# A graph-network kernel whose gather table is cut into 6 blocks of 128 rows and a rest of 16 rows instead of 7 blocks of 112

**Trace summary.** The page is one execution under the profiler, slowest core; times in us unless marked ns, Lnnn a source line. Parts: engine busy times, 40 slices in busy tenths (PEclk is TensorE's granted clock), DMA queues, the critical chain, the costliest instruction groups (busy, mean ns, idle before and its releaser), DMA issues.

```text
span 9622.1 us, 208480 instructions
## 1 busy us (share of the span) xinstructions
PE 8789.0 (91%) x72187; PEld 6327.8 (66%) x72191; DVE 7010.4 (73%) x13550; ACT 3702.5 (38%) x10806; POOL 4954.2 (51%) x4703
## 2 busy tenths in 40 slices
PE   1599999999976999997699999998999998999998
PEld 0366666666524975976477777776777776777776
DVE  2488899999742123122378777777999998999998
ACT  5245444444320002000144444444555554555554
POOL 0588788788750000000175555544777663777662
PEclk9999999999955987987689888888999998999998
DMA  8633333333218864967732222222222221222221
GB/s 303 234 92 101 115 105 105 104 104 103 71 58 338 326 240 185 345 239 283 270 65 65 64 64 64 64 64 47 54 54 53 53 54 42 53 54 54 53 54 36
DMA packets 869111, 1162.86 MB, mean 121 GB/s; under 512 B 269846, under 2 KB 751298, under 8 KB 868118
## 3 DMA queue, kind: packets, MB, share of 16 engines
q1 hardware_dynamic: 674612, 1078.18, 33.9%
q0 software_dynamic: 150336, 28.94, 3.7%
q10 hardware_dynamic: 43426, 45.70, 1.5%
HBM read 1018.14 MB, written 133.22 MB: 120 GB/s over the span
## 4 chain that ended last, share of the span: by engine, by line
PE 66%; DVE 17%; issue 7%; DMA 5%; SPq 4%; ACT 1%; DVEq 0%; ACTq 0%
PE ps L830 16%; PE ps L711 14%; PE ps L909 9%; PE ps L700 6%; DMA arena<-adj 5%; PE ps L788 4%; PE ps L847 3%; SPq L576 3%; DVE arena L1995 3%; DVE dinv L1995 3%; PE ps L720 2%; DVE dinv L1457 2%; DVE invdeg L1457 2%; PE ps L983 2%; PE ps L795 2%
## 5 line engine op out<-in xcount | busy, mean ns | idle before, releaser
L657 POOL DMA_INDIRECT arena<-tab,x_all x3030 | 2939.7, 970 | 3700.1 <-DMA tab<-stage 2239.4
L675 POOL DMA_INDIRECT adj<-acc x1616 | 1960.8, 1213 | 560.2 <-issue 471.5
L909 PE MATMUL ps<-arena 128*128 128x192 bf16 (+1 forms) x16464 | 1167.9, 234 | 172.0 <-DMA arena<-adj 171.3
L909 PEld LDWEIGHTS ps<-arena 128*128 128x128 bf16 x16464 | 1118.2, 103 | 229.8 <-DMA arena<-adj 198.7
L711 PE MATMUL ps<-dinv,acc 112*128 112x384 bf16 x6363 | 1163.8, 342 | 44.0 <-DVE acc L1485 43.5
L1105 ACT ACTIVATE wide<-ps,not_all 128x256 bf16<-128x256 f32 x1616 | 741.0, 485 | 1197.3 <-PE ps L795 1197.3
L711 PE MATMUL ps<-invdeg,acc 112*128 112x384 bf16 x6363 | 1173.7, 344 | 2.8 <-issue 2.8
L1277 ACT ACTIVATE arena<-w_iota,rel 128x128 f32<-128x128 f32 x3232 | 988.8, 388 | 13.1
L711 PEld LDWEIGHTS ps<-dinv,acc 112*128 112x128 bf16 x6363 | 642.1, 104 | 523.7 <-issue 182.3
L711 PEld LDWEIGHTS ps<-invdeg,acc 112*128 112x128 bf16 x6363 | 645.0, 105 | 492.4 <-issue 155.4
L1621 DVE TENSOR_TENSOR arena<-hot_a,threes 128x1024 bf16<-128x1024 bf16 x606 | 738.4, 1218 | 0.0
(11 more groups left out here) (314 smaller groups left out, 14116.1 us busy)
## 6 DMA issues: line engine op xcount, KB each, us to landing
arena<-adj SPq DMA_DIRECT2D x588, 896.0 KB, 6.9
x_all<-src_parts SPq DMA_DIRECT2D x606, 192.0 KB
arena<-rels SPq DMA_DIRECT2D x202, 512.0 KB
arena<-tab SPq DMA_DIRECT2D x1616, 64.0 KB
adj<-zero SPq DMA_DIRECT2D x28, 3136.0 KB, 27.5
arena<-rT SPq DMA_DIRECT2D x404, 128.0 KB
arena<-tab,x_all POOLq DMA_INDIRECT x3030
adj<-acc POOLq DMA_INDIRECT x1616
```

The costliest lines, as they stand in the source:

```text
L657: pool.indirect_dma_start(G[b][:, u, :], None, TABLE[PHASES[p]], bass.IndirectOffsetOnAxis(ap=idx[:, t:t + 1], axis=0)).then_inc(gathered[ ...
L675: pool.indirect_dma_start(adj_cells, bass.IndirectOffsetOnAxis(ap=pair[:, t, 0:1], axis=0), pair16[:, t, 2:3], None).then_inc(celled[g], 16)
L909: last = mm(ps[:, 2 * par + u // 2, u % 2 * W:(u % 2 + 1) * W], ring[i][:, s, u * P:(u + 1) * P], rows[:, j * SC + s, :, :].rearrange("p k ...
```

**Timings so far.**

- time before, median of 3: 9585.77 us (9583.65 to 9609.09)
- profiled execution: 9624.08 us, span 9622.1 us
- mean granted TensorE clock: 0.915
- busy: PE, PEld: 8789.0 us (91%), 6327.8 us (66%)
- busy: DVE, ACT, POOL: 7010.4 us (73%), 3702.5 us (38%), 4954.2 us (51%)
- chain that ended last: PE 66%, DVE 17%, issue 7%, DMA 5%, SPq 4%
- of it, the products of L711: 14%
- L711, first and last start: 4766.6 us, 9548.6 us

**Reference program.**

```python
# 6250 nodes with 16 features, 206250 edges sorted by dst
x = _layernorm(x + _L0_gnn_ref(...))
x = _layernorm(x + _L1_gnn_ref(...))
# layer 2: maximum over the incoming edges
msg = inputs[src] * timestamp
h = jax.ops.segment_max(msg, dst, num_segments=inputs.shape[0])
...
# layer 3, two repeats: a 16x16 matrix per edge
for _ in range(NREPEATS):
    xj = hx[edge_src]
    m = jnp.einsum('ei,eio->eo', xj, W)
    agg = jax.ops.segment_sum(m, edge_dst, num_segments=n_nodes)
    ...
```

**Change tried.** The table lies on 128 partitions in 6 blocks, which hold 768 of the 784 rows. The last 16 rows go into a seventh block three times, at partitions 0, 32 and 64. After the cut into pieces, two copies on VectorE put the second and third piece of those rows beside the first, so that one product over 96 partitions takes all three. A batch has 6 x 3 + 1 = 19 products. VectorE still makes 7 one-hot blocks per batch; the node numbers of the seventh repeat every 32 partitions. The opening of a pass has three more DMAs for the rest and the two copies, and the seventh block is zeroed once.

```diff
--- before.py
+++ after.py
@@ -67,7 +67,10 @@
 STRIPS = 4
 SE = HE // STRIPS
 BL = 7
-BLANES = NB8 // BL
+BLANES = P
+LAST = BL - 1
+LEFT = NB8 - LAST * BLANES
+STACKED = 3 * 32
 SETS = 4
 BITS = 22
 BIG = 3.0e38
@@ -278,7 +281,8 @@
         ends = nc.dram_tensor("ends", [1, 1 + NP], fp32).ap()
         norms = nc.dram_tensor("norms", [2, NP], fp32).ap()
         src_parts = nc.dram_tensor("src_parts", [T // HT, 2, GC], f16).ap()
-        tab_blocks = tab16.rearrange("(b l a) f -> l b (a f)", b=BL, a=A8)
+        tab_blocks = tab16[0:LAST * BLANES * A8, :].rearrange("(b l a) f -> l b (a f)", b=LAST, a=A8)
+        tab_left = tab16[LAST * BLANES * A8:NB8 * A8, :].rearrange("(l a) f -> l (a f)", a=A8)
         dst_tiles = a["dst_r"].rearrange("o (t e) -> (o t) e", e=P)
         adj = nc.dram_tensor("adj", [NG * P * NS, QG], bf16).ap()
         adj_cells = adj.rearrange("s q -> (s q)").unsqueeze(1)
@@ -316,6 +320,7 @@
         parts_in = [sem(f"parts_in{i}") for i in range(SL)]
         x8_in = sem("x8_in")
         x8_cut = sem("x8_cut")
+        left_open = sem("left_open")
         hot8_made, picked, selected, turned, copied = [{p: sem(f"{x}{p}") for p in range(7, NPASS)}
                                                        for x in ("hot8_made", "picked", "selected", "turned", "copied")]
         pe_go = sem("pe_go")
@@ -366,7 +371,7 @@
 
         LIN0, KEYS, SETUP = 3, 15, 49
         PARTED = 9
-        BIAS_CUT = 13
+        BIAS_CUT = 14
 
         def tables(n):
 
@@ -562,7 +567,11 @@
                 load_edges(0, 0)
                 load_edges(1, 1)
                 sp.wait_ge(tbl_out, tables(p - 5))
-                sp.dma_start(x8_whole, tab_blocks).then_inc(x8_in, 16)
+                sp.dma_start(x8_whole[:, 0:LAST, :], tab_blocks).then_inc(x8_in, 16)
+                if p == 7:
+                    sp.wait_ge(left_open, 1)
+                for i in range(3):
+                    sp.dma_start(x8_whole[32 * i:32 * i + LEFT, LAST, :], tab_left).then_inc(x8_in, 16)
                 for j in range(SL, AHEAD + 5):
                     load_parts(j)
                 for k in range(2, NB):
@@ -706,10 +715,11 @@
                 pe.wait_ge(hot8_made[p], j + 1)
                 pe.wait_ge(selected[p], j)
                 pe.sem_inc(pe_go, 1)
-                for b in range(BL):
+                for b in range(LAST):
                     for i in range(3):
-                        last = mm(picked_rows, x8[:, b, i, :], hot8[j % 2][:, b, :],
-                                  start=b == i == 0, stop=b == BL - 1 and i == 2)
+                        mm(picked_rows, x8[:, b, i, :], hot8[j % 2][:, b, :], start=b == i == 0, stop=False)
+                last = mm(picked_rows, x8[0:STACKED, LAST, 0, :], hot8[j % 2][0:STACKED, LAST, :],
+                          start=False, stop=True)
                 last.then_inc(picked[p], 1)
 
             def turn8(p, j):
@@ -723,7 +733,7 @@
 
             def open_gather(p):
 
-                pe.wait_ge(x8_cut, 4 * (p - 6))
+                pe.wait_ge(x8_cut, 6 * (p - 6))
                 gather8(p, 0)
                 for j in range(AHEAD):
                     gather8(p, j + 1)
@@ -1299,9 +1309,9 @@
 
             def cut8(p):
 
-                act.wait_ge(x8_in, 16 * (p - 6))
+                act.wait_ge(x8_in, 64 * (p - 6))
                 act_fn(x8[:, :, 0, :], x8_whole, ACT.Copy).then_inc(x8_cut, 1)
-                act.wait_ge(x8_cut, 4 * (p - 7) + 2)
+                act.wait_ge(x8_cut, 6 * (p - 7) + 2)
                 act_fn(x8[:, :, 1, :], x8_rest, ACT.Copy).then_inc(x8_cut, 1)
                 for j in range(AHEAD):
                     copy8(p, j)
@@ -1447,6 +1457,8 @@
                 elif G == 9:
                     cut_by(12)
                     stt(bias3, bias_piece, is_row[:, 2:3], bias3, ALU.mult, ALU.add).then_inc(bias_cut, 1)
+                    dve.wait_ge(parted, PARTED)
+                    ts(lane_b[:, LAST:BL], strip_row[:, :], float(LAST * BLANES), None, ALU.add).then_inc(bias_cut, 1)
 
             def hot_rows(p, j):
 
@@ -1476,13 +1488,18 @@
             def open_select(p):
 
                 dve.wait_ge(parted, PARTED)
+                dve.wait_ge(bias_cut, BIAS_CUT)
                 hot_rows(p, 0)
-                at = 4 * (p - 7)
-                dve.wait_ge(x8_in, 16 * (p - 6))
+                at = 6 * (p - 7)
+                dve.wait_ge(x8_in, 64 * (p - 6))
                 dve.wait_ge(x8_cut, at + 1)
                 tt(x8_rest, x8_whole, x8[:, :, 0, :], ALU.subtract).then_inc(x8_cut, 1)
                 dve.wait_ge(x8_cut, at + 3)
                 tt(x8[:, :, 2, :], x8_rest, x8[:, :, 1, :], ALU.subtract).then_inc(x8_cut, 1)
+                dve.wait_ge(x8_cut, at + 4)
+                for i in (1, 2):
+                    nc.vector.tensor_copy(x8[32 * i:32 * i + 32, LAST, 0, :], x8[32 * i:32 * i + 32, LAST, i, :]
+                                          ).then_inc(x8_cut, 1)
                 hot_rows(p, 1)
                 for j in range(AHEAD + 1):
                     select8(p, j)
@@ -1911,6 +1928,7 @@
                 tt(node_sums[:, g, j, :], node_sums[:, g, j, :], ps[:, 1, 0:16], ALU.add).then_inc(joined_up, 1)
 
             dve.wait_ge(consts_in, 16 * CONSTS)
+            nc.vector.memset(x8_whole[:, LAST, :], 0.0).then_inc(left_open, 1)
             dve.wait_ge(acc_packed, 16 * GR)
             packed_two("N6", 1, t_pk, acc_pk, dinv_pk, ALU.mult)
             for c in range(2):
```

**Estimate beforehand.** The prediction took TensorE's products to bound pass 7 and VectorE's instructions passes 8 and 9. From 9585.8 us it took 76 us for pass 7 and added 6 us for the openings: 9516 us, range 9490 to 9565 us.

**After the run.** Change in run time: -1.2%.

The changed kernel takes 9479.9 us (median of 4, 9470.3 to 9484.8), beside 9590.4 us for the kernel before (9583.7 to 9609.1): ratio 0.988, 95% interval 0.986 to 0.990. That is 110.5 us less. The range given was 9490 to 9565 us.

What follows compares the result with a forecast made beforehand.

Steps and rivals of the forecast that it cites:

- pass 7 is where most of the gain lies, and TensorE bounds it: Pass 7: its time is that of TensorE's products, TensorE being busy 699.87 of 700 us; VectorE does not take over.
- 0.335 us off a full-clock batch of 7.94 us: Pass 7 batch: 21 products take 3.52 us at full clock, 0.168 us each, so two fewer save 0.335 us.
- the gain of pass 7 at 76 us: Pass 7: 0.376 us saved per batch at mean clock 0.89, over 202 batches, makes 76 us.
- if that share stays: Pass 7: the mean granted clock stays at 0.89, so a batch saves 0.335 / 0.89 = 0.376 us.
- no gain in passes 8 and 9: Passes 8 and 9: VectorE, busy 949.57 of 950 us in pass 8, sets the time, so no gain is counted.
- VectorE's instructions keep their length: Passes 8 and 9: the change leaves the number and length of VectorE's instructions as they are.
- 6 us for the openings: Openings of the three passes: three small DMAs and two dependent copies lengthen each by 2 us, 6 us in all.
- The rival that was named: Pass 7: products over 128 partitions lower the clock from 0.89 to 0.84, giving 9616 us; chance of slower 0.04.

**Why the time fell by more than was predicted.**

Of the 110.5 us that the change saved, 67 are the two products themselves in pass 7, the pass whose batches TensorE bounds. 23 us are passes 8 and 9, and the rest, 16 to 29 us by the set of executions that is compared, goes with TensorE's clock in pass 7. The prediction had the first part at 76 us and the other two at nothing.

**Right: pass 7 is where most of the gain lies, and TensorE bounds it.** The prediction took 0.335 us off a full-clock batch of 7.94 us; it became 7.61 us. It put the gain of pass 7 at 76 us. With the clock held at its full level in both kernels, by a gather issued in two parts and earlier edge loads, the pass gave 67.0 us.

**Wrong: "if that share stays", the mean clock of 0.89 in pass 7.** It rose to 0.93. The low clock in this pass does not come from TensorE's being busy without a pause. Between two gathers TensorE runs 4.42 us of narrow products (16 to 128 columns, and 256 over 13 partitions), and every one of the 69 falls before the change came at the end of that stretch. With the 21 products left as they were and only the gather split around a part of the narrow products, the clock of the pass was 0.996 and the kernel took 9433.4 us for 9602.8 us. Two products fewer changed how often the clock fell: 46 falls for 69, and 38 when two products were left out of the old layout, which took 9469.1 us. In the profiled executions a batch went from 8.89 to 8.23 us, 0.66 us, where the products account for 0.33 us.

In the medians the clock's part is smaller, since the profiled execution of the kernel before was a slow one of a kernel that varies (9558 to 9628 us). With the clock held full the change is worth 94.5 us, without that 110.5 us, so some 16 us are the clock's net; over all executions on record the two are 92 and 121 us, and the clock's net 29 us. It is a difference of differences, net of some 11 us of waits for edge loads that the faster kernel ran into.

The Trainium skill, "TensorE: Matmul & The Clock Gate", section "What's actually happening", says that the array's clock is gated by how busy the array has recently been. The trace agrees that there are two levels, and adds that an engine busy for 1539.87 of 1540 us with narrow products in between still falls.

**Wrong: no gain in passes 8 and 9.** VectorE was busy for 949.57 of 950 us there, and that was read as the only bound. TensorE was just as full, 948.06 us. With 19 products the two passes gave 9.6 and 13.3 us at unchanged clock, 12 us each in the two profiles. By size this is the larger miss beside the medians of 110.5 us. With 21 products in the new layout the passes were back at 7.13 us a batch, for 7.07. With 17 products in them they gained nothing further (9480.1 us, 7.11 and 7.09 us a batch). A price for each single product does not fit that; that a full TensorE had cost these passes time does. The prediction held that VectorE's instructions keep their length. The records of its four multiplications and seven one-hot instructions became shorter, from about 681 and 316 ns to 677 and 310 ns. But with 17 products they read 710 and 344 ns at a batch that is no longer than 7.11 us, so the records do not say what one instruction costs. By what path a full TensorE slows VectorE stays open.

**Wrong in size: 6 us for the openings.** No row had given the estimated 2 us for each. The wait before the gathers of the three passes rose from 43.5 to 45.6 us, 0.7 us each, so the three small loads and two copies were mostly hidden.

**The rival that was named, a clock drawn down by products over 128 partitions, has the wrong sign.** With 21 products over 128 partitions the kernel took 9528.3 us at a clock of 0.95 in pass 7, and with the same products cut to 112 partitions 9641.8 us at 0.88. With 19 products the width hardly matters (9476 to 9484 us at a clock of 0.93 or 0.94), so the wider layout and the shorter gather each raise the clock and their gains do not add. Its sum had a slip too: 202 batches of 8.8 us are 1778 us and not 1790, on which nothing hangs.

**The sum.** Predicted: 76 - 6 = 70 us. Measured: 67 us in pass 7 and 23 us in passes 8 and 9 with their openings at unchanged clock (94.5 us between the medians of that pair), and some 16 us by the clock, 110.5 us in all. The forecast of 9516 us was 36 us too high: 23 us for the passes that were written off, 16 for the clock that was held fixed and 6 for the openings, less 9 us by which pass 7 had been credited too much.

What stays open is why the clock falls exactly as often as it does. Length and width of the gather both enter, and so do pauses: with 19 products, edge loads issued earlier, which took away 11 us of waits, gave 48 us. A rule that would have given 46 falls beforehand was not found.

**What to carry to other kernels.**

Where the mean granted clock of a busy stretch is under 1, look at what TensorE does just before each fall; if it is a run of narrow products, try wide ones in the middle of it before removing any work. In the kernel before, that order alone gave 169 us, more than the change. In the changed kernel that order and loads issued about 3 us earlier gave 9333 us together, where the change alone gave 9480 us, and neither gave more than 48 us alone. When two engines are both over 99% busy, a gain on one of them need not be zero because the other is full: here two products fewer gave 0.06 us of a batch of 7.13 us, and the next two nothing.

**What the runs showed of the hardware that had not been expected.**

- With 21 products a batch, the products' width in partitions moved the clock though not their own duration (326 ns at the full clock for both): over 128 partitions pass 7 ran at 0.95, over 112 partitions at 0.88, 113 us apart in time. With 19 products it ran at 0.93 over either width.
- TensorE's clock fell 69 times in a pass in which the engine was never idle, always at the end of 4.42 us of narrow products, and 2 times when the longest such run was cut by a split gather.
- Two edits to pass 7 that were worth 48 and 43 us alone gave 147 us together (9480 to 9333 us): with the loads alone the clock stayed at 0.94, with the split alone waits for edge loads kept the batch at 8.0 us and the clock at 0.97.
- Passes 8 and 9, with VectorE busy for over 99.9% of the time, became shorter when TensorE lost two of 21 products (7.13 to 7.07 us a batch), and no shorter when it lost two more.
